# Index copies left out of the indirect transfers, and expert weights loaded into the weight buffer itself, in an attention block with a mixture of experts

### What is the reference?

```python
# x (16, 256, 256), ctx_768 (16, 256, 192): 4096 tokens of 256; float32
v = layernorm(x) @ Wv.T + bv                     # to 128
t = ctx_768 @ Wt.T + bt                          # to 128
x = x + tanh(g_xattn[0]) * dots(v, t) / max(|v| |t|, 1e-8)     # per batch, 256 x 256
h = layernorm(x)
shared = (silu(h @ sw1) * (h @ sw2)) @ sw3       # 256 -> 1024 -> 256
scores = sigmoid(h @ router_w)                   # 16 experts, top 2 by scores + expert_bias
routed = sum over the two chosen experts e of
         scores[e] * (silu(h @ w1[e]) * (h @ w2[e])) @ w3[e]   # 256 -> 256 -> 256
x = x + tanh(g_ffn[0]) * (shared + routed)
```

### What does the change do?

The index tiles and their copies go; the indirect transfers take their indices from `sloti`, `idx` and `posi`, and the GpSimd loops are written out. Each expert's float32 weights are loaded into the place in `WR` of the next expert, whose cast comes later, five of them as soon as the text product is done (all of the text context read), seven after the attention stage, four after the routing; the last of each run goes through `STAGE`. The arena is laid out anew, with the text context at the end of `WR`. The half-casts are spread as two and one a step instead of two for six steps and then 2, 1, 1, 1.

```diff
@@ -144,9 +140,8 @@
             return a
 
         route_at = arena_at[0]
-        CTX = arena([2, TOK])
+        SHST = arena([WSH])
         TT = arena([TOK])
-        SHST = arena([WSH])
         SQT = arena([2, CW])
         XL = arena([TPC, D])
         XT = arena([KD, CW])
@@ -154,6 +149,10 @@
         SQV = arena([CW])
         M = arena([TPC, D])
         DG = arena([TPC, P])
+        SLOT = 2 * WE
+        arena_at[0] = E * SLOT - 2 * 2 * TOK
+        CTX_FROM = -(-arena_at[0] // SLOT)
+        CTX = arena([2, TOK])
 
         stage_f = STAGE[:, :, :].rearrange("p a b -> p (a b)")
         XL2 = stage_f[:, 0:TPC * D].rearrange("p (a b) -> p a b", a=TPC)
@@ -173,8 +172,19 @@
         INCB = arena([NT // 2 + NT, E])
         PA = arena([NT, E])
         PB = arena([NT, E])
-        assert arena_at[0] <= 2 * 2 * TOK
-        UNDER = -(-arena_at[0] // (2 * WE))
+        UNDER = -(-arena_at[0] // SLOT)
+        assert UNDER * SLOT <= 2 * WSH
+
+
+        def raw_slot(k):
+            return WR[:, k * SLOT:(k + 1) * SLOT].bitcast(F32)
+
+        CUT_ORDER = [(e - 1, raw_slot(e)) for e in range(CTX_FROM, E)] + [(E - 1, STAGE[:, 0, :])]
+        EARLY = len(CUT_ORDER) - 1
+        CUT_ORDER += [(e - 1, raw_slot(e)) for e in range(UNDER + 1, CTX_FROM - 1)] + [(CTX_FROM - 2, STAGE[:, 1, :])]
+        LATE = len(CUT_ORDER)
+        CUT_ORDER += [(e - 1, raw_slot(e)) for e in range(1, UNDER)] + [(UNDER - 1, STAGE[:, 0, :])]
+        assert sorted(e for e, _ in CUT_ORDER) == list(range(E))
         OH = [OH0, OH1]
         m1 = sb("m1", [P, NT], F32)
         rm = sb("rm", [P, NT], F32)
...
@@ -314,7 +321,7 @@
             return (NRUN - u + 3) // 4
 
 
-        CUTS = [0] * (J + 2) + [2] * (J - 2) + [2, 1, 1, 1] * (J // 2)
+        CUTS = [0] * (J + 2) + [2, 1] * (J + 2) + [1, 1]
         assert len(CUTS) == NSA and sum(CUTS) == 2 * E
 
         block = ctx.enter_context(nc.Block())
@@ -345,6 +352,20 @@
             sp.wait_ge(c_ready, 1)
             sp.dma_start(slot_token.rearrange("(p b) o -> p (b o)", p=P), zero_idx[:, :]).then_inc(table_zeroed, 16)
 
+            def load_raw(m):
+                e, raw = CUT_ORDER[m]
+                at = raw[:, 0:W3E].rearrange("p (k w n) -> p k w n", k=KD, w=2)
+                for w, a in enumerate((routed_w1, routed_w2)):
+                    sp.dma_start(at[:, :, w, :], a[e:e + 1, :, :].rearrange("e (k p) n -> p (e k) n", p=P))\
+                        .then_inc(ld_raw[m], 16)
+                sp.dma_start(raw[:, W3E:WE].rearrange("p (k n) -> p k n", n=D),
+                             routed_w3[e:e + 1, :, :].rearrange("e (k p) n -> p (e k) n", p=P))\
+                    .then_inc(ld_raw[m], 16)
+
+            sp.wait_ge(t_mm, NC)
+            for m in range(EARLY):
+                load_raw(m)
+
             def store_chunk(c):
                 sp.wait_ge(xl2, c + 1)
                 sp.dma_start(xrow_tiles[:, ds(c * TPC, TPC), :], XL2).then_inc(st_rows, 16)
@@ -363,24 +384,15 @@
             sp.wait_ge(st_rows, NC * 16)
             sp.wait_ge(st_xt, NC * 16)
 
-            def stage(e, u):
-                at = STAGE[:, u, 0:W3E].rearrange("p (k w n) -> p k w n", k=KD, w=2)
-                for w, m in enumerate((routed_w1, routed_w2)):
-                    sp.dma_start(at[:, :, w, :], m[ds(e, 1), :, :].rearrange("e (k p) n -> p (e k) n", p=P))\
-                        .then_inc(ld_stage[u], 16)
-                sp.dma_start(STAGE[:, u, W3E:WE].rearrange("p (k n) -> p k n", n=D),
-                             routed_w3[ds(e, 1), :, :].rearrange("e (k p) n -> p (e k) n", p=P))\
-                    .then_inc(ld_stage[u], 16)
-
+            sp.wait_ge(added, 2 * NC)
             sp.wait_ge(r_mm, NC)
-            for u in range(2):
-                stage(UNDER + u, u)
-
-            for first, last, expert in ((1, (E - UNDER) // 2, UNDER), ((E - UNDER) // 2, E // 2, UNDER - E)):
-                with sp.Fori(first, last) as i:
-                    for u in range(2):
-                        sp.wait_ge(w_lo, i * 4 + (2 * u - 2))
-                        stage(i * 2 + (u + expert), u)
+            for m in range(EARLY, LATE):
+                load_raw(m)
+            sp.wait_ge(routed_ok, 1)
+            for m in range(LATE, E - 1):
+                load_raw(m)
+            sp.wait_ge(w_lo, 2 * EARLY + 2)
+            load_raw(E - 1)
 
             def store_block(i, u):
                 sp.wait_ge(b_yev, i * 4 + (u + 1))
@@ -481,78 +493,53 @@
             pool.wait_ge(slots_ok, 1)
             pool.wait_ge(table_zeroed, 16)
 
-            def scatter(i, u, first=False):
-
-                t = i * 8 + 4 * u
-                if not first:
-                    pool.wait_ge(scat[u], i * (8 * 16))
-                pool.sem_inc(pool_apart, 1)
-                pool.tensor_copy(ixs[:, u], sloti[:, :, ds(t, 4)])
-                pool.tensor_copy(tks[:, u, :], tokid[:, ds(t, 4)]).then_inc(ix_copy, 1)
-                pool.wait_ge(ix_copy, i * 2 + (u + 1))
-                pool.sem_inc(pool_apart, 1)
-                for n in range(4):
-                    for k in range(2):
-                        pool.indirect_dma_start(out=slot_token, in_=tks[:, u, n:n + 1], in_offset=None,
-                                                out_offset=bass.IndirectOffsetOnAxis(
-                                                    ap=ixs[:, u, k, n:n + 1].bitcast(U32), axis=0))\
-                            .then_inc(scat[u], 16)
-
-            for u in range(2):
-                scatter(0, u, True)
-            with pool.Fori(1, NT // 8) as i:
-                for u in range(2):
-                    scatter(i, u)
+            def scatter(t):
+
+                u = t // 4 % 2
+                if t >= 8 and t % 4 == 0:
+                    pool.wait_ge(scat[u], t // 8 * (8 * 16))
+                for k in range(2):
+                    pool.indirect_dma_start(out=slot_token, in_=tokid[:, t:t + 1], in_offset=None,
+                                            out_offset=bass.IndirectOffsetOnAxis(
+                                                ap=sloti[:, k, t:t + 1].bitcast(U32), axis=0))\
+                        .then_inc(scat[u], 16)
+
+            for t in range(NT):
+                scatter(t)
             for u in range(2):
                 pool.wait_ge(scat[u], NT // 8 * 8 * 16)
             pool.dma_start(idx[:, :], slot_token.rearrange("(p b) o -> p (b o)", p=P)).then_inc(ld_idx, 16)
             pool.wait_ge(ld_idx, 16)
             pool.wait_ge(st_rows, NC * 16)
 
-            def fetch(i, u, first=False):
-                b = i * 4 + u
-                if not first:
-                    pool.wait_ge(b_tx, i * 4 + (u - 3))
-                pool.sem_inc(pool_apart, 1)
-                pool.tensor_copy(ixb[:, u:u + 1], idx[:, ds(b, 1)]).then_inc(b_ix, 1)
-                pool.wait_ge(b_ix, b + 1)
-                pool.sem_inc(pool_apart, 1)
+            def fetch(b):
+                u = b % 4
+                if b >= 4:
+                    pool.wait_ge(b_tx, b - 3)
                 pool.indirect_dma_start(out=XG[:, u, :], out_offset=None, in_=xrow,
                                         in_offset=bass.IndirectOffsetOnAxis(
-                                            ap=ixb[:, u:u + 1].bitcast(U32), axis=0)).then_inc(xg[u], 16)
-
-            for u in range(4):
-                fetch(0, u, True)
-            with pool.Fori(1, NBLK // 4 - 1) as i:
-                for u in range(4):
-                    fetch(i, u)
-            for b in range(NBLK - 4, NRUN):
-                fetch(b // 4, b % 4)
+                                            ap=idx[:, b:b + 1].bitcast(U32), axis=0)).then_inc(xg[u], 16)
+
+            for b in range(NRUN):
+                fetch(b)
 
 
             pool.wait_ge(b_tx, NRUN)
             for u in range(4):
                 pool.wait_ge(st_y[u], blocks_in_slot(u) * 16)
 
-            def bring(i, u, first=False):
-                t = i * 4 + u
-                if not first:
-                    pool.wait_ge(cmb, i * 8 + (2 * u - 6))
-                pool.sem_inc(pool_apart, 1)
-                pool.tensor_copy(ixc[:, u, :], posi[:, :, ds(t, 1)].rearrange("p a b -> p (a b)")).then_inc(c_ix, 1)
-                pool.wait_ge(c_ix, t + 1)
-                pool.sem_inc(pool_apart, 1)
+            def bring(t):
+                u = t % 4
+                if t >= 4:
+                    pool.wait_ge(cmb, 2 * (t - 3))
                 for k in range(2):
                     pool.indirect_dma_start(out=YG[:, u, k, :], out_offset=None, in_=yrow,
                                             in_offset=bass.IndirectOffsetOnAxis(
-                                                ap=ixc[:, u, k:k + 1].bitcast(U32), axis=0))\
+                                                ap=posi[:, k, t:t + 1].bitcast(U32), axis=0))\
                         .then_inc(yg[u], 16)
 
-            for u in range(4):
-                bring(0, u, True)
-            with pool.Fori(1, NT // 4) as i:
```

(29 more changed lines are left out.)

### What did one profiled run look like?

One profiled execution on the slowest core, in us unless ns is written; L12 is line 12 of the kernel. 1 busy time (PEld: TensorE's weight loads), 2 busy tenths in 40 slices (PEclk: granted clock), 3 DMA queues, 4 the chain that ended last, 5 costly groups with the idle time before them and its releaser, 6 DMA issues.

```text
span 625.3 us, 12373 instructions
## 1 busy us (share of the span) xinstructions
PE 565.5 (90%) x3334; PEld 360.7 (58%) x3335; DVE 383.4 (61%) x874; ACT 250.9 (40%) x546; POOL 302.8 (48%) x396
## 2 busy tenths in 40 slices
PE   4998899899999997578999999999999999889995
PEld 2566678664555554235666666666666555445553
DVE  2449999768888764325555555555555366545664
ACT  3455664762256552223433343333433332223331
POOL 1015473424277777755444444444440266652662
PEclk9798797899999999669999999999999999999999
DMA  8941242232027463023333333333452133271342
GB/s 223 296 172 35 109 158 103 101 121 84 34 87 236 119 184 100 4 70 104 109 105 105 101 108 103 108 101 109 102 105 69 44 79 107 76 238 31 111 144 68
DMA packets 52366, 69.72 MB, mean 112 GB/s; under 512 B 8256, under 2 KB 44416, under 8 KB 52336
## 3 DMA queue, kind: packets, MB, share of 16 engines
q1 hardware_dynamic: 42816, 48.41, 24.1%
q0 software_dynamic: 8944, 18.83, 11.9%
q10 hardware_dynamic: 576, 2.10, 0.9%
HBM read 46.30 MB, written 23.01 MB: 111 GB/s over the span
## 4 chain that ended last, share of the span: by engine, by line
PE 51%; DVE 16%; issue 14%; POOL 8%; DMA 4%; ACT 3%; another core or an unknown queue 1%; SPq 1%; POOLq 1%; DVEq 0%; ACTq 0%
PE bank L1393 14%; PE bank L1476 14%; PE bank L1414 8%; PE bank L1496 6%; POOL ROWS L546 4%; DMA WR<-in_ctx_t 2%; POOL X L454 2%; PE bank L1485 2%; PE bank L1465 2%; DVE WR L826 2%; PE bank L1251 1%; DVE st L854 1%; DMA ROWS<-yrow,ixc 1%; DVE G L1064 1%
## 5 line engine op out<-in xcount | busy, mean ns | idle before, releaser
L1393 PE MATMUL bank<-XTC,WS 128*128 128x512 f16 x768 | 180.4, 385 | 1.4 <-issue 1.4
L1414 PE MATMUL bank<-WS,GS 128*128 128x256 f16 x768 | 98.1, 280 | 28.2 <-DVE GS L1070 15.7
L1393 PEld LDWEIGHTS bank<-XTC,WS 128*128 128x128 f16 x768 | 76.1, 99 | 82.0 <-issue 7.5
L1476 PE MATMUL bank<-WR,XTB 128*128 x474 | 115.4, 379 | 6.3 <-DVE XTB L1130 3.8
L520 POOL DMA_INDIRECT ROWS<-xrow,ixb x79 | 77.1, 976 | 65.4 <-POOL ixb L517 59.9
L1414 PEld LDWEIGHTS bank<-WS,GS 128*128 128x128 f16 x768 | 74.0, 100 | 58.7 <-DVE GS L1070 25.8
L1064 DVE SCALAR_TENSOR_TENSOR G<-bank,SIL 128x512 f32<-128x512 f32 x63 | 43.5, 690 | 71.8 <-ACT SIL L681 57.6
L1137 DVE SCALAR_TENSOR_TENSOR G<-bank,SIL 128x256 f32<-128x256 f32 x79 | 33.6, 425 | 84.2 <-ACT SIL L736 47.0
L546 POOL DMA_INDIRECT ROWS<-yrow,ixc x64 | 64.0, 1001 | 37.9 <-issue 21.6
L681 ACT ACTIVATE SIL<-bank 128x512 f32<-128x512 f32 x63 | 37.6, 596 | 111.6 <-PE bank L1393 88.6
L496 POOL DMA_INDIRECT slot_token<-tks,ixs x64 | 70.3, 1098 | 23.5 <-issue 17.1
(11 more groups left out here) (146 smaller groups left out, 735.6 us busy)
## 6 DMA issues: line engine op xcount, KB each, us to landing
STAGE<-in_routed_w SPq DMA_DIRECT2D x48, 256.0 KB
yrow<-ROWS SPq DMA_DIRECT2D x79, 128.0 KB, 1.7
X<-in_x SPq DMA_DIRECT2D x4, 1024.0 KB, 13.9
xrow<-STAGE SPq DMA_DIRECT2D x8, 512.0 KB, 2.9
xtd<-STAGE SPq DMA_DIRECT2D x8, 512.0 KB, 2.6
out<-X SPq DMA_DIRECT2D x7, 512.0 KB
WR<-in_ctx_t SPq DMA_DIRECT2D x4, 768.0 KB, 12.3
WR<-in_shared_w SPq DMA_DIRECT2D x3, 1024.0 KB, 15.4
```

The source lines that it names most:

```text
L1393: last = pe.matmul(acc[:, :], WS[:, wx, at:at + P], XTC[:, u, xx, k, :], start=(k == 0 and m == 0), stop=(k == KD - 1 and m == 2))
L1414: last = pe.matmul(acc, GS[:, a, gx, i * P:(i + 1) * P], WS[:, wx, at:at + D], start=(j == 0 and m == 0 and i % 2 == 0), stop=(j == J - 1 ...
L1476: last = pe.matmul(bank[u][:, :], XTB[:, u, xx, k, :], w, start=(k == 0 and m == 0), stop=(k == KD - 1 and m == 2))
```

### How long did it take before?

| | |
|---|---|
| time, median of 3 runs | 631.09 us (624.83 to 632.0) |
| span of the profiled execution | 625.3 us |
| the three timed runs, beside that span | 624.83, 632.0 and 631.09 us |
| PE busy | 565.5 us (90%) |
| VectorE busy | 383.4 us (61%) |
| GpSimd busy | 302.8 us (48%) |
| ScalarE busy | 250.9 us (40%) |
| DMA | 69.72 MB, mean 112 GB/s |

### Did it help?

Faster: a run takes 3.8% less time than it did.

The changed kernel takes 605.5 us, median of 4 runs, against 631.11 us for the kernel before on the same chip. The ratio is 0.962, 95% interval 0.9552 to 0.9689: 24 us, between 20 and 28. The profiled execution has a span of 603.4 us against 625.3 us. One of the four runs, at 618.09 us, was disturbed (longer than the others, at a lower granted clock), and such runs are left out of every ratio here, though not out of the medians.

The account below looks back on a forecast made before the run. Weight-load waits, then the scatter-to-gather chain, were to bound the first expert block's start, gathers the combination, PE the expert blocks; 12 - 2 + 7, 17 us off 631, gave about 613 us, range 603 to 622.

Parts of the forecast that it names:

- the first place: End of the first shared-expert stretch: the first expert block, starting at 286.83 us, was to come 12 us earlier.
- the second chain: Scatters, index table, first gather: becomes the limit close behind; 64 issues end near 265 us, first gather near 269.5 against 276.32.
- 12 us for this step: Start of the expert blocks: gain with scatters and first gather as limit, block products near 274.5 us against 286.83.
- first reason: First shared stretch: casts held up by weight loads waiting for two staging slots; early loads remove up to 25 us.
- The idle PE: Before the first expert block: PE idles some 10 us and may restart at the low clock, taking back about 2 us.
- The combination: Last stage: GpSimd tile 3.35 us to about 2.55; 7 of PE's 9.4 us wait for VectorE comes back.
- 12 - 2 + 7: Whole kernel: 12 us at the first expert block, less 2 for PE's low clock, plus 7 in the combination: 17 us.
- The early loads: Attention stage: 3.9 MB from about 38 us meet an idle queue until the first store at 54 us, costing at most 1 us.
- the worst case: Loads and denser gathers delay row stores and scatters; first block no earlier, attention stage 5 us longer: 636 us.

### Why was the prediction right, and where its reasons were not?

The prediction was 613 us, range 603 to 622, faster by over 2% with a chance of 0.83. The measured 605.5 us lies inside the range, on its fast side. The main cause is that the copies of indices on GpSimd are gone: with only the copies, and the loops around them, taken out of the kernel before it took 612.19 us against 633.87 us, ratio 0.963, where the whole change measured 0.962. It works at two places. The total came out inside the range although one of its two reasons for the first place was wrong.

**The start of the expert blocks.** The prediction called the chain of 64 scatters, table read and first gather the second chain, which becomes the limit once the loads are early. Its sizes held: it gave the end of the scatters as 265 us, the first gather as 269.5 and the first block as 274.5; they were 263.5, 267.7 and 274.0. Some of that closeness is luck, for the shared stretch began 2.5 us earlier than in the trace that it counted from: from the first shared product on, it gave 151.8 us to the first block, and 153.8 were measured. Its 12 us for this step are 10.4 against the first trace of the kernel before and 8.6 against the second. And the chain was the limit already. In a second trace of the unchanged kernel PE ran through its shared steps and waited 21.2 us for the first gathered rows. With the copies out of the 64 scatters alone, and gathers, combination, loads and casts as before, the first block came 7.1 us earlier (155.37 instead of 162.45 us after the first shared product); with the copies out of the gathers and the combination too, 9.2 us earlier (153.23).

**The staged weight loads.** The prediction's first reason, that waits for weights in two staging slots hold up the shared stretch and that early loads remove up to 25 us, is the step that failed. The waits stood in the trace of one execution, and were not for weights there: a cast waited for a load once between 175 and 295 us, for 0.9 us. The same program traced again did not have them, nor did the kernel with staged loads and no index copies, whose first block came 153.23 us after the first shared product, as early as the changed kernel's (153.81). Most of the time lost in the stalls lay in the wait for the gather in any case: they put the first block of that execution some 4 us later, counted from its first gather, and not 25. In the later comparison on one chip the changed kernel took 607.66 us and the one with staged loads 609.98 us (ratios 0.9652 and 0.9685, with overlapping intervals); the means of the runs that the ratios count are 2.7 us apart, with an estimated interval from -1 to 6, and the traces are equal within 0.2 us from the first shared product to the end. So what the loads bring is small, if anything, and would lie in the attention stage. One measurement stays open: with loads and casts changed and the copies kept, the ratio was 0.9853 (0.9775 to 0.9932), while the stages of its trace behind the attention stage were 0.6 to 2.0 us shorter than before, and with the copies gone no trace shows such a gain. What stalled PE and ScalarE in that one execution is not settled either. ScalarE was idle for 13.8 us in three waits before a SiLU that the profile puts down to "remote", that is, to nothing that it shows on this core, and the DMA share was between 0.01 and 0.07 from 250 to 265 us.

**The idle PE.** The prediction had PE idle for some 10 us and then at the low clock, for 2 us. It was idle for 14.45 us. The first two groups of products after it took 2.77 and 2.69 us where they take 1.47 and 1.46 at full clock, 2.5 us more. The granted clock was 1.00 from 200 to 256 us, that is the level of 2.4 GHz, 0.54 from 270 to 277 us, close to the level of 1.2 GHz, and 1.00 again from 277 to 300 us. The Trainium skill, "TensorE: Matmul & The Clock Gate", section "Part 1: The HAM clock gate (the "warmup" mystery)", states that the gate sets the array's clock by how busy PE has recently been, which fits these rows. About half of the 2.5 us is no loss against the kernel before, whose second trace has the same rows product at 2.77 us after its own wait of 21.2 us. The idle time was longer because PE's steps were through at 256.1 us and not at 262: they take 3.90 us each, not the 4.23 that the prediction added up, the shared stretch began 2.5 us earlier, and the last rows product came after the wait and not before it.

**The combination.** The prediction expected 7 of the 9.4 us that PE waits there. The part from the last expert rows to the end went from 135.9 to 126.0 us, 9.9 us: this term was mis-sized by 3. A token tile took GpSimd 3.35 us with its copy and takes 2.5 us without, which is enough for the gathers to keep ahead of VectorE: it had waited 13.3 us for gathered rows and no longer waits for any, and of PE's wait 0.7 us is left. The traced kernels with the copies kept in the combination needed 135.86 to 136.63 us (138.02 in the longest execution of the changed kernel with only these put back), those without 126.04 to 126.47.

**The sum.** 12 - 2 + 7 is 17 us, which off 631 gives 614 and not the 613 of the forecast. In the stages that the change acts on, from the first shared product to the end, the changed kernel is 19.4 us shorter than the first trace of the kernel before (10.4 up to the first block, -0.8 in the expert blocks, 9.9 after them) and 18.0 us shorter than the second (8.6, -0.4 and 9.8). The measured 24 us (20 to 28) is more, and so are the 22 us between the medians of the later comparison. Part of the difference is that executions of one kernel differ in the attention stage, by 6.0 us between the two traces of the kernel before, whose granted clock from 20 to 40 us was 0.83 and 0.62; the prediction took its stages from an execution of 624.83 us and its total from a median of 631. Whether the change also makes the better beginning more frequent stays open: both traces of the changed kernel have it, and one of the two of the kernel before, but two other kernels with the early loads do not (0.60 and 0.50).

**The early loads** were feared to cost 1 us, or 5 in the worst case. The first and the fifth store of rows were issued at 54.39 and 99.47 us before and at 54.23 and 99.42 us with 3.9 MB of loads ahead of them, so they cost the attention stage nothing in these two executions; issued after the attention stage instead, they left the time as it was (607.44 against 607.66 us).

### What carries over to other kernels?

Issuing an indirect transfer costs its engine about a microsecond here, and a copy of its index with the wait for it costs another wherever it stands between two of them: where many stand in a row ahead of other work, read indices where they stand. Before a wait seen in one trace becomes the reason for a rebuilding, trace the same kernel again, see which instruction the wait stands before, and look for the second chain that would end just behind the first: it decides what the first one is worth. Judge a change stage by stage, from a point that both kernels share, when executions differ at their start.

### What did the runs show of the hardware that was not expected?

The same program, the kernel before, granted PE a mean clock of 0.83 in one execution and 0.62 in another from 20 to 40 us, and reached its first shared product at 122.66 and 128.65 us; the changed kernel gave 120.19 us at 0.83 and 120.74 at 0.94. One execution of the eleven traced ones had PE idle for 17.5 us in all between 200 and 310 us, and ScalarE for 13.8 us in waits for nothing that the profile shows, with the DMA engines nearly idle from 250 to 265 us, and its span was still shorter than that of the other traced execution of its kernel (625.3 against 629.9 us). A scatter of 128 single words takes GpSimd 0.96 us at its shortest but 1.15 us in the mean of the changed kernel's 64, with single ones of up to 1.78 us; the last ten, from 251 us on, all took 0.96 or 0.97 us. What lengthens the others is not shown: VectorE's last two casts, at 253.68 and 257.58 us, ran beside scatters of 0.97 and 0.96 us.
